# Attention scores in row tiles: two heads at once, masks ahead of them, maxima rows placed by DMAs

### What does this kernel compute?

```python
# a0: cross attention, head size 8, strictly causal (token 0 sees itself)
scores = einsum('bhsd,bhtd->bhst', qh, kh) * 8 ** -0.5
scores = where(triu(ones, k=0).at[0, 0].set(False), -inf, scores)
x = x + (softmax(scores) @ vh) @ Wo.T + bo
# f0: self attention in 64 columns, head size 4, rope, causal; then 8 experts of 256, the best 2
scores = where(tril(ones), einsum('bhqd,bhkd->bhqk', rope(q), rope(k)) / sqrt(4), -inf)
x = x + (softmax(scores) @ v) @ w_up        # and then the first experts
# a1: cross attention, head size 8, rope, biases, no mask
scores = einsum('bhqd,bhkd->bhqk', rope(q), rope(k)) * 8 ** -0.5
x = x + (softmax(scores) @ v) @ Wo.T + bo   # and then the second experts, with a capacity
```

### Which lines change?

Each head's stack gets a row tile of its own: 64 rows at head size 8 (two tiles), 32 at size 4 (four tiles). The stack's rest is zeros, ones in the K part at two rows of its group, and in the Q part the two halves of the negated maxima of every group. K is copied plainly, once. Two heads' products are issued one behind the other, with different row tiles and into different PSUM banks. The masks of a bank are written by one matmul ahead of the products. The maxima rows go from PSUM to a small tile and from there by one DMA for each row tile into the Q stacks. GpSimd writes zeros and ones ahead of each layer. The layer f0 has all its groups in one transposed bank instead of two.

```diff
+        self.rows = 64 if hd == 8 else 32
+        self.tiles = P // self.rows
+        self.groups = H // self.tiles
+        self.halves = self.groups // QUAD
+
+        self.banks = []
+        for first, step in [(h, 2) for h in range(0, H, H // 2)] if hd == 8 else [(0, 4), (2, 4)]:
+            for i in range(TPB):
+                k = 4 if causal and i == 0 else 2
+                for h in range(first, first + 4 * step, k * step):
+                    self.banks += [(h + u, step, k, i, P if k == 4 else S) for u in range(2)]
         self.late = rope and ctx
-
...
+        units = len(self.banks) // 2
+        self.cuts = [units * c // 8 for c in (0, 1, 3, 4, 5, 7, 8)] if units == 8 else [0, 1, 2, 3, 4, 5, 6]
+
+        def sums(lo, hi):
+            return [(f"S{n}", "w", "dve") for n in range(2 * self.cuts[lo], 2 * self.cuts[hi])]
+
         seq = [("xT", "f", "act"), ("Q0", "w", "dve")] + ([] if ctx else [("cT", "f", "act")])
         seq += [("m", "b", "dve"), ("K0", "w", "act"), ("qk", "f", "dve" if rope else "act"), ("o1", "d", "dve")]
-        seq += [(f"S{n}", "w", "dve") for n in range(half // 2)]
-        seq += [("Q1", "w", "dve"), ("K1", "w", "dve"), ("o2", "d", "act")]
-        seq += [(f"S{n}", "w", "dve") for n in range(half // 2, half)]
+        seq += sums(0, 2)
+        if self.halves == 2:
+            seq += [("Q1", "w", "dve"), ("K1", "w", "dve")]
+        seq += [("o2", "d", "act")]
+        seq += sums(2, 3)
         seq += [("o3", "d", "dve"), ("v", "w", "act")]
-        seq += [(f"S{n}", "w", "dve") for n in range(half, 2 * half)]
+        seq += sums(3, 6)
         self.seq = seq
...
+    def place(self, h):
+
+        return h // self.tiles, slice(self.rows * (h % self.tiles), self.rows * (h % self.tiles + 1))
...
+            def place_maxima(b):
+
+                sp.wait_ge(s["b_dve"], b.of(1, 1))
+                n = 2 * L.groups
+                for j in range(L.tiles):
+                    top = L.rows * (j + 1)
+                    sp.dma_start(QS[b.par][top - n:top, 0:L.groups, :],
+                                 bcast(m_rows[b.par][n * j:n * (j + 1), :], 1, L.groups)).then_inc(maxima_in[b.par], 16)
+
...
+        def set_slots(pool, L):
+
+            n = LAYERS.index(L)
+            if n:
+                before_it = LAYERS[n - 1]
+                pool.wait_ge(A[before_it.name]["w_ready"], B * before_it.fills("w"))
+                pool.sem_inc(stands["pool"], 1)
+            done = slots_done(L) - SLOTS_STEPS[L.name]
+            room = [T[:, :, 0:TPB * H * L.rows].rearrange("p a (n r) -> p a n r", r=L.rows) for T in parts]
+            for T in room:
+                pool.memset(T[:, :, :, L.stack:], 0.0).then_inc(slots_set, 1)
+            pool.wait_ge(slots_set, done + 2)
+            for T in room:
+                heads = T[:, 1].rearrange("p (i g j) r -> p i g j r", i=TPB, g=L.groups)
+                for g in range(L.groups):
+                    pool.memset(heads[:, :, g, :, L.stack + 2 * g:L.stack + 2 * g + 2], 1.0).then_inc(slots_set, 1)
+
         def slots_of(L, f):
 
...
             def empty_k(m):
 
-                bank = item(m, "K0")[:].bitcast(BF16)[0:MROW, 0:L.quad * S].rearrange("r (g t) -> r g t", t=S)
-                dst = KS[m.par][0:MROW].rearrange("r (g j) t -> r g j t", j=L.per_group)
-                col = 0 if L.per_group == 2 else 2
-                for j in range(L.per_group):
-                    last = act.activation(dst[:, 0:L.quad, j, :], bank, ACT.Copy,
-                                          scale=hmask[0:MROW, col + j:col + j + 1])
-                last.then_inc(s["w_act"], 1)
+                bank = item(m, "K0")[:].bitcast(BF16)[:, 0:QUAD * S]
+                act.activation(KS[m.par][:, 0:QUAD, :], bank.rearrange("r (g t) -> r g t", t=S), ACT.Copy)\
+                    .then_inc(s["w_act"], 1)
 
...
             def empty_q(f, n):
-                bank = item(f, f"Q{n}")[:].bitcast(BF16)
-                dve.tensor_copy(QS[f.par][0:MROW, L.quad * n:L.quad * (n + 1), :],
-                                bank[0:MROW, 0:L.quad * S].rearrange("r (g t) -> r g t", t=S)).then_inc(s["w_dve"], 1)
+                bank = item(f, f"Q{n}")[:].bitcast(BF16)[:, 0:QUAD * S]
+                dve.tensor_copy(QS[f.par][:, QUAD * n:QUAD * (n + 1), :], bank.rearrange("r (g t) -> r g t", t=S))\
+                    .then_inc(s["w_dve"], 1)
 
             def empty_k(m):
 
-                bank = item(m, "K1")[:].bitcast(BF16)[0:MROW, 0:L.quad * S].rearrange("r (g t) -> r g t", t=S)
-                dst = KS[m.par][0:MROW].rearrange("r (g j) t -> r g j t", j=L.per_group)
-                col = 0 if L.per_group == 2 else 2
-                for j in range(L.per_group):
-                    last = dve.tensor_scalar(dst[:, L.quad:2 * L.quad, j, :], bank, hmask[0:MROW, col + j:col + j + 1],
-                                             None, ALU.mult)
-                last.then_inc(s["w_dve"], 1)
+                bank = item(m, "K1")[:].bitcast(BF16)[:, 0:QUAD * S]
+                dve.tensor_copy(KS[m.par][:, QUAD:2 * QUAD, :], bank.rearrange("r (g t) -> r g t", t=S))\
+                    .then_inc(s["w_dve"], 1)
 
             def maxima(f, lo, hi):
-                for n in range(lo, hi):
-                    h, k, i, t = L.maxima[n]
+                for n in range(2 * L.cuts[lo], 2 * L.cuts[hi]):
+                    h, step, k, i, t = L.banks[n]
                     bank = item(f, f"S{n}")
-                    dve.tensor_reduce(row_max[:, i, h:h + k], bank[:, 0:k * t].rearrange("p (h t) -> p h t", t=t),
-                                      AX.X, ALU.max).then_inc(s["w_dve"], 1)
+                    dve.tensor_reduce(less_max[:, i, h:h + step * (k - 1) + 1:step],
+                                      bank[:, 0:k * t].rearrange("p (h t) -> p h t", t=t),
+                                      AX.X, ALU.max, negate=True).then_inc(s["w_dve"], 1)
 
             def minus_max(f):
 
                 at = lambda k: f.of(MAX_STEPS, k)
                 dve.wait_ge(s["w_dve"], f.of(L.empties("w", "dve"), L.empties("w", "dve")))
-                dve.tensor_scalar(m_tok[:, :, MROW:MROW + H], row_max[:], -1.0, None, ALU.mult).then_inc(s["max"], 1)
+                value = less_max[:].rearrange("p i (g j) -> p i g j", j=L.tiles)
+                split = m_tok[:].rearrange("p i (j g c) -> p i g j c", j=L.tiles, c=2)
+                dve.tensor_copy(split[:, :, :, :, 0], value).then_inc(s["max"], 1)
                 dve.wait_ge(s["max"], at(1))
-                dve.tensor_tensor(max_hi[:], row_max[:], m_tok[:, :, MROW:MROW + H], ALU.add).then_inc(s["max"], 1)
-                dve.wait_ge(s["max"], at(2))
-                dve.tensor_scalar(m_tok[:, :, MROW + H:MROW + 2 * H], max_hi[:], -1.0, None, ALU.mult)\
-                    .then_inc(s["max"], 1)
+                dve.tensor_tensor(split[:, :, :, :, 1], value, split[:, :, :, :, 0], ALU.subtract).then_inc(s["max"], 1)
 
             def empty_m(b):
 
-                bank = item(b, "m")[:].bitcast(BF16)[MROW:P, 0:S]
-
-                few = 4 // L.per_group
-                dve.tensor_copy(QS[b.par][MROW:P, 0:few, :], bcast(bank, 1, few)).then_inc(s["max"], 1)
-                dve.tensor_copy(QS[b.par][MROW:P, few:L.groups, :], bcast(bank, 1, L.groups - few)).then_inc(s["b_dve"], 1)
...
-                for g in range(L.quad):
+                for g in range(QUAD):
                     for i in range(TPB):
-                        c = (i * L.groups + L.quad * n + g) * MROW
-                        last = pe.transpose(bank[0:MROW, g * S + i * P:g * S + (i + 1) * P],
-                                            parts[m.par][:, "QK".index(name), c:c + MROW], ident_b)
+                        c = (i * L.groups + QUAD * n + g) * P
+                        last = pe.transpose(bank[:, g * S + i * P:g * S + (i + 1) * P],
+                                            parts[m.par][:, "QK".index(name), c:c + P], ident_b)
                 last.then_inc(s["w_ready"], 1)
 
             def row_scores(at, lo, hi):
 
                 m = at.m
-                for n in range(lo, hi):
-                    h0, k, i, t = L.maxima[n]
-                    bank = claim(f"S{n}", at)
-                    if n in (0, len(L.maxima) // 2):
-
-                        quad = 0 if n == 0 else 1
+                for n in range(2 * L.cuts[lo], 2 * L.cuts[hi], 2):
+                    banks = [claim(f"S{n + u}", at) for u in range(2)]
+                    if n in (0, len(L.banks) // 2) and n // (len(L.banks) // 2) < L.halves:
+
+                        quad = n // (len(L.banks) // 2)
                         if quad == 0:
                             emptied(m, "Q0")
                         emptied(m, f"K{quad}")
+                    h0, gap, k, i, t = L.banks[n]
+                    if L.causal:
+                        for bank in banks:
```

(130 more changed lines are left out.)

91 lines of the change are left out of this document (32 added, 59 removed).

### What does the profiler show before the change?

The page is one execution under the profiler, slowest core; times in us unless marked ns, Lnnn a source line. Parts: engine busy times, 40 slices in busy tenths (PEclk is TensorE's granted clock), DMA queues, the critical chain, the costliest instruction groups (busy, mean ns, idle before and its releaser), DMA issues. The chain is left out here.

```text
span 961.0 us, 18196 instructions
## 1 busy us (share of the span) xinstructions
PE 692.8 (72%) x6284; PEld 491.0 (51%) x6285; DVE 536.2 (56%) x1378; ACT 381.5 (40%) x664; POOL 333.8 (35%) x406
## 2 busy tenths in 40 slices
PE   2699999838999996417777516989898851498760
PEld 2577787626777774403444314656565440365540
DVE  4777777437777863672333236788887468021110
ACT  2265665513555654204333202566665520232210
POOL 2322111033222200335677513222221012678765
PEclk9999999955999999558999955899999955699875
DMA  6700000000000000051111130000000015222332
GB/s 200 240 7 8 6 0 2 2 1 1 2 2 0 1 2 1 23 68 38 44 48 45 25 101 6 7 13 6 0 1 1 2 44 89 44 36 33 42 26 19
DMA packets 36434, 29.70 MB, mean 31 GB/s; under 512 B 5431, under 2 KB 31370, under 8 KB 36372
## 3 DMA queue, kind: packets, MB, share of 16 engines
q1 hardware_dynamic: 26772, 19.37, 8.3%
q0 software_dynamic: 9600, 9.50, 6.2%
HBM read 19.37 MB, written 10.52 MB: 31 GB/s over the span
## 5 line engine op out<-in xcount | busy, mean ns | idle before, releaser
L971 DVE TENSOR_REDUCE row_max<-W 128x4 f32<-128x512 f32 (+1 forms) x320 | 205.4, 684 | 74.3 <-PE W L1464 54.9
L749 ACT ACTIVATE PT<-ST 128x768 f32<-128x768 f32 (+1 forms) x192 | 161.9, 879 | 84.1 <-PE ST L1496 56.3
L1461 PE MATMUL W<-KS,QS 96*128 96x256 bf16 (+1 forms) x768 | 135.5, 271 | 22.9 <-DVE KS L963 7.1
L1461 PEld LDWEIGHTS W<-KS,QS 96*128 96x128 bf16 x768 | 73.3, 102 | 63.0 <-issue 15.7
L1492 PE MATMUL ST<-QS,KS 128*128 128x256 bf16 x384 | 103.1, 280 | 2.5 <-DVE QS L990 2.1
L1515 PE MATMUL OT<-PT,VA 128*32 128x256 f32 (+1 forms) x1536 | 89.4, 350 | 1.0 <-ACT PT L749 1.0
L1464 PE MATMUL W<-const_b 128*128 128x128 bf16 x512 | 85.4, 228 | 0.0
L523 POOL TENSOR_TENSOR qk_s<-qk_s,qk_t 128x256 f32<-128x256 f32 (+1 forms) x16 | 15.9, 995 | 183.6 <-DVE qk_t L936 183.6
L646 POOL DMA_INDIRECT out<-w_sb,to_row x40 | 62.6, 1565 | 20.3 <-issue 10.4
L1443 PE MATMUL W<-const_b,parts 128*96 128x128 bf16 x640 | 57.8, 238 | 12.9 <-POOL parts L543 9.0
L507 POOL TENSOR_TENSOR rstd<-var_eps,half_neg 128x2 f32<-128x2 f32 x24 | 16.9, 705 | 138.5 <-DVE var_eps L898 138.5
(11 more groups left out here) (248 smaller groups left out, 1428.0 us busy)
## 6 DMA issues: line engine op xcount, KB each, us to landing
token_rows<-rows SPq DMA_DIRECT2D x4, 1032.0 KB, 11.6
ctx<-in_ctx SPq DMA_DIRECT2D x16, 128.0 KB, 2.2
w_sb<-in_L_ffn_w SPq DMA_DIRECT2D x2, 1024.0 KB, 7.3
cf_sb<-in_L_ffn_c_fc SPq DMA_DIRECT2D x1, 2048.0 KB, 15.3
w_sb<-block_out SPq DMA_DIRECT2D x8, 256.0 KB, 4.6
out<-X SPq DMA_DIRECT2D x1, 1024.0 KB, 5.1
const_f<-const_c SPq DMA_DIRECT2D x1, 672.5 KB, 7.8
PT<-token_rows,in_from POOLq DMA_INDIRECT x40, 2.6
```

Source lines behind the costliest of these rows:

```text
L749: act.activation(PT[p % 4][:, :, 0:L.cols], ST[p % 2][:, :, 0:L.cols], ACT.Exp, scale=L.scale).then_inc(s["exp"], 1)
L971: dve.tensor_reduce(row_max[:, i, h:h + k], bank[:, 0:k * t].rearrange("p (h t) -> p h t", t=t), AX.X, ALU.max).then_inc(s["w_dve"], 1)
L1461: last = pe.matmul(bank[:, j * t:(j + 1) * t], QS[m.par][0:MROW, h // L.per_group, i * P:(i + 1) * P], KS[m.par][0:MROW, h, 0:t], start=Tr ...
```

### How long did it take before?

| what | before |
|---|---|
| time, median of 3 (lowest to highest) | 960.97 us (960.18 to 963.61) |
| the profiled execution, span | 961.0 us |
| TensorE matmuls busy | 692.8 us (72%), 6284 instructions |
| TensorE weight loads busy | 491.0 us (51%) |
| VectorE busy | 536.2 us (56%), 1378 instructions |
| ScalarE busy | 381.5 us (40%) |
| GpSimd busy | 333.8 us (35%) |
| DMA of one batch of context (128 KB), issue to landing | 2.2 us |
| first and last copy of attention output out of PSUM | 64.4 and 766.5 us |

### What was expected?

TensorE was taken to bound the two causal layers, TensorE with VectorE the third. Sum: 961 - 28 (causal layers) - 16 (third layer) + 7 (DMAs) = 924 us, 8 times in 10 between 893 and 950.

### Did it help?

Slower: a run takes 10.1% more time than it did.

The changed kernel took 1058.65 us (median of 5, 1056.53 to 1064.32) beside 961.42 us before: a ratio of 1.101, 95% interval 1.098 to 1.105. It is slower by about 97 us, where 37 us less had been forecast.

What follows compares the result with a forecast made beforehand.

Steps and rivals of the forecast that it cites:

- What bounds the kernel: TensorE sets the pace of the two causal layers (29.80 and 28.70 of 30 us busy); TensorE and VectorE together bound the third.
- Pairs overlap: Paired score-row matmuls in different array rows: 256-column products save half of 0.11 us each if overlapping; 128-column products gain nothing.
- 28 us saved in the two causal layers: In the causal layers, 32 overlapped 256-column products save 1.8 us a batch; over eight batches and two layers, 28 us.
- TensorE at full clock throughout: Unstated in the prediction: its sum has no term for a slower TensorE clock in any layer.
- 16 us saved in a1: In the third layer TensorE saves 3.5 us a batch, but VectorE's relief of about 2 us limits it: 2 us x 8.
- 7 us for the DMAs: Maxima travel by DMA between the copy out of PSUM and first scores: 0.3 us a batch shows, over 24 batches.
- The way to the other side: Row tiles do not overlap, DMA latency stands bare at 1 us x 24, VectorE's relief worth little: 975 us; slower 0.08.

### Why was the prediction wrong?

The main cause of the outcome, shown by a run: in the middle layer f0 the products in four row tiles of 24 and 32 rows hold TensorE's granted clock at 0.58 instead of 1.00 (1.2 GHz most of the time instead of 2.4). With two tiles of 64 rows in f0 instead, and the same pairs, masks and DMAs (the heads of a tile are added up), the kernel took 1002.3 us instead of 1058.7, 56 of the 97 us lost, and the clock was 0.96; with f0's products over all 128 rows it took 1001.7 us and the clock was 1.00. Second, the maxima's way by DMA: with the waits for it taken away on top (the scores left without maxima), 977.2 us, another 25 us. The remaining 17 us to the 960 of the kernel before were not tested one by one; 14 of them lie at the layers' starts.

- **What bounds the kernel.** The prediction said TensorE in the two causal layers, TensorE and VectorE together in the third. For the causal layers that holds: VectorE's busy time fell by 46.8 us over the kernel and the first layer a0 still got slower. For the third layer a1 it does not hold as said. Without the DMA waits its batch took 20.2 us as before, though VectorE was busy for 98.6 us in seven of them instead of 110.0 and TensorE for 112.4 instead of 125.0: less work on both engines did not shorten the period.
- **Pairs overlap.** Right, and more than said: eight products of 128 columns, which the prediction counted as no gain because each needs its own weight load, took 0.33 us from the first to the next group, 0.22 us for the overlapped columns and 0.11 us lost.
- **28 us saved in the two causal layers.** This step failed. It halved the columns and left the changes of tiling out of the sum. Masks use the full array, products a row tile, so the array changes its mode twice for every group, at 0.11 us each: masks and scores of two heads take 0.59 us in tiles and 0.55 us over the full array. About 28 changes a batch, 16 around scores and 12 around row scores, are worth 3.1 us of a0's batch, more than the 2.6 us that the halved columns save. With every product of all layers over 128 rows a0's period was 19.2 us against 19.7 with tiles.
- **TensorE at full clock throughout.** This is the step that cost most. The sum took it for granted without saying it, as every row it used had 1.00; in f0 it cost 56 us. The clock falls under load: in the changed kernel TensorE is busy 10.00 of 10 us in 316 to 326 us and granted 0.50 there. With tiles of 64 rows in f0's first batches only, the clock was 0.92 to 1.00 until 276 us and 0.50 from 284 to 300 us, with narrow tiles and 8.00 of 8 us busy. The Trainium skill, "TensorE: Matmul & The Clock Gate", Part 1, sets the full clock against how busy the engine has been; here the profile's busy time was full and the clock was not, and the measurement decides. Gaps are not the cause either: while TensorE waited for the DMAs (309 to 315 us) the clock was 1.00, and without these waits f0 still had 0.63 (from 290 to 370 us; over its seven periods 0.70, against 0.59 with them). In a1, with tiles of 64 rows, the clock over seven periods was 0.88, against 0.96 before and 0.96 with all products over 128 rows; what that cost was not measured by itself.
- **Why f0 and not a0.** Open. Two tiles of 32 rows in a0 left its clock at 0.95. f0 has four tiles, at four places of the array, and less full-array work a batch; doubling f0's transposes moved its clock from 0.58 to 0.65 only. Width and number of places were never changed apart in f0, so which of them brings the slow clock is not shown.
- **16 us saved in a1.** The period went up by 0.6 us instead of down by 2. The tiles do save: without them it was 21.7 us against 20.8. VectorE's relief was 1.6 us a batch, not 2, and it was not paid out. The DMA takes 0.6 us a batch (20.2 without the wait), and claiming two of three banks at once makes TensorE's row products wait for the reductions, 20.9 us over this layer where the kernel before has 2.0; the last is read from the waits, not tested.
- **7 us for the DMAs.** The term was mis-sized: 0.3 us a batch was taken, from a landing of 2.2 us for one load. There are two or four DMAs a batch on one queue, issued in 0.6 to 0.8 us each, and in f0 TensorE could go on only 4.8 us after the first issue. Taking the waits away brought 1.3 us a batch in a0 (19.7 to 18.3), 1.8 us in f0 with tiles of 64 rows (20.1 to 18.4) and 0.6 us in a1. The edit also takes away any wait for the maxima themselves, but the kernel before waited only 0.4 to 0.9 us in a whole layer for them to be placed.
- **The way to the other side.** The prediction named tiles that do not overlap and a bare DMA latency, 975 us. The second half happened; the first did not, and the two other costs, changes of mode and the clock, were not named.

### What carries over to other kernels?

Row tiles paid here where no full-array work stood between them (0.9 us a batch in a1) and not where masks did (a0). So count the changes between tile shapes, at 0.11 us each here, before the halved columns, and keep masks or other full-array work out of the alternation. After a change that narrows what TensorE's matmuls use, look at the granted clock of that stage before the busy share, since an engine that is busy all the time can stand at half speed. A placement by several small DMAs on one queue costs their issues in sequence and not one landing; give it that much independent work in front, or one DMA.

### What did the runs show of the hardware?

- A change between full array and row tiles costs 0.11 us at 2.4 GHz; going on to another row tile costs nothing (0.23 us for 512 overlapped columns in a1). At 1.2 GHz it is the same time: in f0 two masks of 256 columns started 0.54 us ahead of the next group, where 512 columns take 0.43.
- Two matmuls in different row tiles and different PSUM banks overlap, at 256 and at 128 columns and with their weight loads: four of 256 and eight of 128 both take 0.33 us, of which 0.11 is the change of mode.
- The granted clock fell to 0.50 in a stretch where TensorE was busy 8.00 of 8 us, once its products used four tiles of 24 and 32 rows. With two tiles of 64 rows throughout it was 0.96 in the same layer, and with two tiles of 32 rows in the first layer 0.95.
- Four DMAs of 16 KB from SBUF to SBUF took 3.32 us to issue, and the matmul that waited for them started 4.8 us after the first issue.
